# Maxima of attention scores searched by halves: three banks for the search, four for the weights, and a new order of joins and routes

## The chip, the cores and the metric

The kernel runs on one core of a Trainium2 chip. The metric is the device time of one execution in microseconds, the median of several runs. The core has an engine for matrix products (PE in the profile), a vector engine (DVE), a scalar engine for activations (ACT), a general engine (POOL) and a queue engine that issues transfers (SP).

## The reference

The input x is 4 sequences of 1024 tokens of width 128, in float32. Two layers are applied, each a sandwich of three steps with a layer norm ahead of every step:

```python
x = x + 0.5 * token_mix(layernorm(x))        # L0_ffn: shift by one token, sigmoid gate, squared relu
x = x + attention(layernorm(x))              # 16 heads of width 8, 4 key/value heads, rope, softmax over 1024 keys
x = x + 0.5 * token_mix(layernorm(x))
x = x + 0.5 * mixture(layernorm(x))          # shared expert and 8 experts of width 352, top 2 of 8
x = x + recurrence(layernorm(x))             # h[t] = -exp(log_a) * h[t-1] + b[t], scan over 1024 tokens
x = x + 0.5 * mixture(layernorm(x))
```

The softmax of the attention is `exp(s - max(s))` over the keys, divided by its sum.

## The kernel before

The stages run one after the other: load, token mix, projection (q, k, v), attention (`attention_stage`), what is left of its output projection, token mix, mixture 1, recurrence (`recurrence_stage`), mixture 2, output. The change touches three of them.

**Attention** (L674 to L1000) goes through 16 units (a sequence and a key/value head), each with 4 heads, 1024 queries and 1024 keys. A unit has two half units of 512 queries. Two passes are made over the scores. The first pass, `pass1` and `fill` at L812 to L826, computes for 128 queries of one head the scores against all 1024 keys: two matmuls ("sides") with 64 rows of the array each, of 512 keys each, into one tile of two PSUM banks (`s1_ps`, two such tiles). DVE takes the maximum of 1024 elements (`take_maximum`, L920 to L924). A half unit has 16 of these tiles. When all are there, DVE turns them into two rounded parts of minus the maximum (`split_maxima`, L926 to L935), PE transposes them (`turn_maxima`), ACT copies them (`copy_maxima`, L978) and SP puts them as extra rows beside the queries. The second pass, `scores` at L836 to L843, computes the scores again with keys on the partitions and queries along the row, less the maximum, into one of three banks (`st_ps`, `BANKS = 3`); ACT takes the exponent of each bank (L988), and `values` (L845 to L856) multiplies the weights of four heads with the values in a bank of its own (`pv_ps`).

The first pass of unit n+1 is woven into the second pass of unit n. The order of PE is written out by hand in `half_unit`, for each of 8 steps (`kt`, 128 keys): scores of head 0, a tile of the first pass, scores of head 1, scores of head 2, a tile of the first pass, (in step 1 the transpose of the maxima), scores of head 3, and then the values of the step before. PE takes its instructions in that order; a wait in front of one holds all behind it. The score of tile m waits until the exponent of tile m - 3 is done, and a tile of the first pass until the maximum two tiles earlier is done.

In the last unit there is no first pass left; the second slot of steps 1 to 12 holds the output projection of finished sequences (`widen`, `project`), which uses the two tiles of the first pass.

**Mixture** (`routed_stage`): tokens go in four groups of 1024. For a group DVE normalizes (`norm`), PE transposes (`turn_rows`), ACT copies (`copy_turned`), PE computes the router's logits (`logits`), DVE picks two experts and computes a slot for each token (`shift`, `first_choice`, `second_choice`, `place_rows`), and POOL scatters the rows into the slots by 64 indirect DMAs in all (L1581). The loop over the experts waits for the last scatter. The order on DVE for the first group was `norm(0)`, `shift(0)`, `norm(1)`, `first_choice(0)`.

**Recurrence** (`recurrence_stage`, L1662 on): for a sequence, `join(b)` on DVE adds the two expert rows of a token and takes statistics, `own.root` on ACT takes the square root, `finish(b)` on DVE makes the factors of the norm, then ACT normalizes chunks of 512 tokens, PE transposes and multiplies, ACT makes the drive (L1777), DVE scans (L1723), PE multiplies, DVE adds (L1729). The order on DVE was join 0, join 1, finish 0, finish 1, and join 2 and 3 ahead of the first and second scan; ACT took the roots of sequences 0 and 1 at once, and the other two after its chunks 1 and 2.

Of the kernel before, what the change touches and what calls it, by code (L numbers as in the profile page):

```python
# [673 lines left out]
def attention_stage(k, units):  # L674
# [4 lines left out]
    s = k.sems("s1_full s1_max st_full exp_done pv_done o_copied m_turned m_copied m_upper m_split "  # L679
# [8 lines left out]
    BANKS = 3  # L688
    SENT = 16 * G
    with ExitStack() as ctx:  # L690
        v2 = [k.sb(f"v2{j}", [P, KT, VW], ctx=ctx) for j in range(2)]
        maxima = k.sb("maxima", [P, 2, PAIRS, G // PAIRS, HT], ctx=ctx)
# [4 lines left out]
        s1_ps = [k.ps(f"s1{j}", [P, T], ctx) for j in range(2)]  # L697
# [3 lines left out]
        wide_ps, out_ps = ([s1_ps[j][:, c * CH:(c + 1) * CH] for c in range(2)] for j in range(2))  # L701
# [17 lines left out]
        def following(i, n, half):  # L719

            return (i, n, 1) if half == 0 else (i, n + 1, 0)

# [15 lines left out]
        def _(sp):  # L738
# [9 lines left out]
            def half_unit(i, n, half, before):  # L748
# [7 lines left out]
                if half == 1 and exists(i, n + 2):  # L756

                    sp.wait_ge(s["s1_full"], nth(u * 32 + 32))
                    units.load1(sp, u + 2, n % 2)
# [51 lines left out]
        def _(pe):  # L811
            def fill(n, half, m, into):  # L812

                t, r = m // G, m % G
                for side in range(2):
                    rows = slice(side * SIDE, (side + 1) * SIDE)
                    last = pe.matmul(into[:, side * CH:(side + 1) * CH],  # L817
                                     q1[n % 2][rows, half, head(r), t * P:(t + 1) * P],
                                     k1[n % 2][rows, :], start=True, stop=True)
                last.then_inc(s["s1_full"], 1)  # L820
# [44 lines left out]
            def project(c):  # L865
                pe.wait_ge(s["cols_ready"], nth(c + 1))
                after(pe, s["added"], c - 1)
                attended.project(pe, units.w, c, out_ps[c % 2]).then_inc(s["out_ready"], 1)

            def between(i, n, half, kt, tile):  # L870

                step = half * KT + kt
                if exists(i, n + 1):
                    pass1(i, n + 1, half, 2 * kt + tile)
# [6 lines left out]
            def half_unit(i, n, half, before):  # L881

                u = unit(i, n)
                if half == 0:
# [4 lines left out]
                    else:  # L889
                        pe.wait_ge(s["s1_max"], nth(U * 32))  # L890
# [17 lines left out]
            for half in range(2):  # L908
                for m in range(TILES):
                    if half and m == 4:  # L910
                        turn_maxima(0, 0, 0)
                    if half or m > 1:
                        pe.wait_ge(s["s1_max"], nth(half * TILES + m - 1))
                    fill(0, half, m, s1_ps[m % 2])
# [4 lines left out]
        def _(dve):  # L919
            def take_maximum(i, n, half, m):  # L920
                t, r = m // G, m % G
                dve.wait_ge(s["s1_full"], nth(unit(i, n) * 32 + half * TILES + m + 1))
                dve.reduce_max(maxima[:, half, r % 2, r // 2, t:t + 1], s1_ps[m % 2][:, :], AX.X)\  # L923
                   .then_inc(s["s1_max"], 1)  # L924

            def split_maxima(i, n, half):  # L926

                h = unit(i, n) * 2 + half
                dve.wait_ge(s["s1_max"], nth((h + 1) * TILES))
                after(dve, s["m_turned"], h)  # L930
                found = maxima[:, half, :, :, :].rearrange("p a g t -> p (a g t)")
                dve.tensor_scalar(minus[:, 0, :].bitcast(F32R), found, -1.0, None, ALU.mult).then_inc(s["m_upper"], 1)
                dve.wait_ge(s["m_upper"], nth(h + 1))
                dve.scalar_tensor_tensor(minus[:, 1, :].bitcast(F32R), found, -1.0, minus[:, 0, :],
# [18 lines left out]
            for c in range(attended.EARLY):  # L953
# [4 lines left out]
                attended.add(k, dve, c, out_ps[c % 2]).then_inc(s["added"], 1)  # L958
# [918 lines left out]
```

## Time and profile before

| | us |
|---|---|
| runs | 1531.56, 1529.36, 1530.41; median 1530.41 |
| profiled execution, its time | 1531.36 |
| its span in the trace | 1529.5 |
| PE busy | 1320.7 (86% of the span) |
| DVE busy | 1072.2 (70%) |
| ACT busy | 905.6 (59%) |
| POOL busy | 317.7 (21%) |

Times in the trace are counted from the start of the span. The attention stage lies between about 112 and 841 us. Between 178.23 and 600.26 us, in the middle of it, PE was busy 420.83 of 422.03 us, DVE 382.80 and ACT 345.03, and the granted clock of TensorE was 1.00, that is 2.4 GHz. Matmuls are pipelined and the records overlap, so that a busy PE need not be at its peak; a short wait can lie under the end of the record before it. An idle time in square brackets is that of the engine ahead of the instruction, with what ended it.

### The profile page before, as it was taken

The page shows a single profiled execution, that of the slowest core. Times are in us where ns is not written, and L with a number is a line of the kernel's source. Part 1 is how long each engine was busy: PE and PEld are TensorE (multiplying, and loading weights), DVE is VectorE, ACT ScalarE, POOL GpSimd, SP SyncE. Part 2 cuts the span into 40 slices and gives each one's busy share as a digit, 9 for nine tenths or more (in the row PEclk, how much of TensorE's full clock was granted, in tenths as well). Part 3 has the DMA queues.
Part 4 walks back from the last instruction along what each step waited for, and adds up shares of the span by engine and source line. Part 5 has one row for each costly group of instructions (what it writes and reads, how often), then busy time and mean ns, then how long its engine had stood idle before and what let it go on. Part 6 is the DMA issues. An engine that isn't in the chain of part 4 may idle for free. (4 is left out here: it accounts for less than half of the span.)

```text
span 1529.5 us, 30090 instructions
## 1 busy us (share of the span) xinstructions
PE 1320.7 (86%) x8000; PEld 776.9 (51%) x8001; DVE 1072.2 (70%) x1991; ACT 905.6 (59%) x2045; POOL 317.7 (21%) x335
## 2 busy tenths in 40 slices
PE   3767999999999999999998468979996479879993
PEld 2532333333333333333333355559996356579993
DVE  4639899999999999999972476745553766535554
ACT  5631788888888888888876454425453533335551
POOL 1250000000000000000000115744443007734442
PEclk9885999999999999999999688989998679989997
DMA  6964232322333333222210001122222101122225
GB/s 219 342 163 135 82 95 66 99 87 91 102 96 95 96 103 103 82 76 94 80 52 4 16 1 37 51 58 63 59 61 87 47 2 51 52 63 60 60 56 174
DMA packets 77638, 128.54 MB, mean 84 GB/s; under 512 B 17002, under 2 KB 54512, under 8 KB 75912
## 3 DMA queue, kind: packets, MB, share of 16 engines
q1 hardware_dynamic: 68864, 110.76, 24.0%
q0 software_dynamic: 8704, 16.93, 3.4%
q8 instruction: 34, 0.56, 0.2%
q14 instruction: 36, 0.29, 0.1%
HBM read 65.75 MB, written 62.40 MB: 84 GB/s over the span
## 5 line engine op out<-in xcount | busy, mean ns | idle before, releaser
L923 DVE TENSOR_REDUCE attend_maxima<-attend_s 128x1 f32<-128x1024 f32 x512 | 601.8, 1220 | 67.0 <-PE attend_s L817 64.2
L988 ACT ACTIVATE attend_weights<-attend_st 128x512 f32<-128x512 f32 x1024 | 531.9, 599 | 130.7 <-PE attend_st L842 127.7
L842 PE MATMUL attend_st<-mix_q,mix_k 64*128 64x512 f32 x1024 | 370.6, 448 | 3.3 <-ACT attend_weights L988 2.1
L842 PEld LDWEIGHTS attend_st<-mix_q,mix_k 64*128 64x128 f32 x1024 | 169.2, 185 | 326.6 <-ACT attend_weights L988 295.9
L817 PE MATMUL attend_s<-mix_k,mix_q 64*128 64x512 f32 x1024 | 311.6, 465 | 21.5 <-DVE attend_maxima L923 10.8
L854 PE MATMUL attend_pv<-attend_weights,attend_v 128*32 128x512 f32 x2048 | 274.2, 607 | 1.7
L1589 POOL DMA_INDIRECT results<-moe_y,moe_index x144 | 141.5, 982 | 186.9 <-DVE moe_y L1367 182.9
L1350 DVE TENSOR_TENSOR moe_hidden<-moe_silu,moe_up 128x352 f32<-128x352 f32 x144 | 75.1, 521 | 125.1 <-ACT moe_silu L1555 121.8
L1555 ACT ACTIVATE moe_silu<-moe_gate 128x352 f32<-128x352 f32 x144 | 66.8, 464 | 148.8 <-PE moe_up L1460 148.8
L817 PEld LDWEIGHTS attend_s<-mix_k,mix_q 64*128 64x128 f32 x1024 | 127.1, 191 | 53.1 <-DVE attend_maxima L923 31.9
L798 POOL COPY attend_v<-mix_values 128x256 f32 (+1 forms) x16 | 6.4, 400 | 608.7 <-PE attend_pv L854 608.4
L1483 PE MATMUL moe_down<-w_down,moe_ht 128*128 (+1 forms) x864 | 121.0, 276 | 0.1
L1483 PEld LDWEIGHTS moe_down<-w_down,moe_ht 128*128 128x128 f32 (+1 forms) x864 | 107.7, 191 | 1.3 <-issue 0.5
L1581 POOL DMA_INDIRECT regions<-mix_pairs,recur_moe_slot x64 | 61.6, 963 | 106.2 <-DVE recur_moe_slot L1277 87.9
L854 PEld LDWEIGHTS attend_pv<-attend_weights,attend_v 128*32 128x32 f32 x2048 | 40.8, 108 | 65.9 <-issue 36.7
L1581 POOL DMA_INDIRECT regions<-mix_pairs,mix_moe_slot x64 | 62.6, 978 | 56.1 <-DVE mix_moe_slot L1277 37.8
L1471 PE MATMUL moe_ht<-ident,moe_hidden 128*128 128x128 f32 (+1 forms) x432 | 71.3, 274 | 3.1 <-issue 2.4
L1357 DVE TENSOR_TENSOR moe_xt_lower<-moe_turn,moe_xt_upper 128x128 fp32r<-128x128 f32 x144 | 42.0, 292 | 37.9 <-ACT moe_xt_upper L1567 31.6
L1516 ACT ACTIVATE moe_sh_silu<-moe_gate 128x512 f32<-128x512 f32 (+1 forms) x48 | 28.6, 596 | 61.3 <-PE moe_up L1402 61.3
L1207 DVE TENSOR_TENSOR moe_sh_hidden<-moe_sh_silu,moe_up 128x512 f32<-128x512 f32 (+1 forms) x48 | 32.9, 685 | 40.3 <-ACT moe_sh_silu L1516 39.9
L1456 PE MATMUL moe_gate<-mix_upper_gate,moe_xt_upper 128*128 x144 | 59.8, 415 | 0.0
L1471 PEld LDWEIGHTS moe_ht<-ident,moe_hidden 128*128 128x128 f32 (+1 forms) x432 | 52.3, 136 | 10.8 <-issue 7.3
(218 smaller groups left out, 1809.4 us busy)
## 6 DMA issues: line engine op xcount, KB each, us to landing
regions<-filler SPq DMA_DIRECT2D x58, 585.0 KB, 4.7
mix_q<-query_halves SPq DMA_DIRECT2D x64, 256.0 KB
moe_rows<-regions SPq DMA_DIRECT2D x144, 65.0 KB, 1.8
mix_q<-query_halves SPq DMA_DIRECT2D x128, 64.0 KB
mix_pairs<-results SPq DMA_DIRECT2D x8, 1024.0 KB, 8.5
query_halves<-mix_q_parts SPq DMA_DIRECT2D x16, 256.0 KB, 6.4
mix_k<-key_halves SPq DMA_DIRECT2D x64, 64.0 KB
attended_sums<-attend_o_sb SPq DMA_DIRECT2D x128, 18.0 KB
```

The lines of the kernel that those rows point to most:

```text
L817: last = pe.matmul(into[:, side * CH:(side + 1) * CH], q1[n % 2][rows, half, head(r), t * P:(t + 1) * P], k1[n % 2][rows, :], start=True, ...
L842: pe.matmul(st_ps[m % BANKS][:, :], k2[n % 2][rows, kt * P:(kt + 1) * P], q2[n % 2][rows, half, g, :], start=True, stop=True).then_inc(s[" ...
L854: last = pe.matmul(pv_ps[head(r) * 32:(head(r) + 1) * 32, :], v2[n % 2][:, kt, :], weights[kt % 2][:, r, :], start=(kt == 0), stop=(kt == ...
L923: dve.reduce_max(maxima[:, half, r % 2, r // 2, t:t + 1], s1_ps[m % 2][:, :], AX.X)\
L988: act.activation(weights[kt % 2][:, r, :], st_ps[(kt * 4 + r) % BANKS][:, :], ACT.Exp, scale=SCALE)\
L1350: dve.tensor_tensor(hidden[j % 2][:, :], silu[j % 2][:, :], up_ps[j % 2][:, 0:F], ALU.mult)\
L1456: pe.matmul(out[j % 2][:, 0:F], xt_upper[j][:, :], upper, start=True, stop=False)
L1471: last = pe.transpose(ex_ht_ps[0:width, h, :], hidden[(j - 1) % 2][:, first:first + width], k.ident[:, :])
L1483: last = pe.matmul(down_ps[j % 2][:, 0:D], ht[j % 2][0:width, h, :], w["down"][0:width, ds(e, 1), h, :].rearrange("p a f -> p (a f)"), sta ...
L1555: act.activation(silu[j % 2][:, :], gate_ps[j % 2][:, 0:F], ACT.Silu).then_inc(x["ex_silu_done"], 1)
L1581: pool.indirect_dma_start(slots[:, :], bass.IndirectOffsetOnAxis(m["slot"][c][:, n:n + 1], 0), m["rows"][c][:, n, :], None).then_inc(scatt ...
L1589: pool.indirect_dma_start(results[:, :], bass.IndirectOffsetOnAxis(index[j][:, :], 0), y[j][:, :], None, bounds_check=B * T * CHOICES - 1, ...
```

## The change

In the attention the tile of the first pass is cut in two. Each side (512 keys) has a bank of its own, out of three (`KEY_BANKS`), and DVE takes the maximum of each half by itself, side 1 first. A half unit now has 32 halves of 512 in place of 16 tiles of 1024. The two maxima of a tile go to different places, and `split_maxima` begins with a new instruction that takes the larger of the two. The bank that this frees goes to the weights: `BANKS` is 4, and a score waits for the exponent four tiles earlier. `freed` says how many maxima must be done before a half may be filled: all up to the third before it. The output projection in the last unit has one bank in place of two tiles' halves (`out_ps`), so `project(c)` waits for the add of c - 1.

In the mixture `norm(1)` comes ahead of `shift(0)` on DVE, and `logits` waits for each of its two chunks by itself, ahead of that chunk's matmuls. In the recurrence each join is followed at once by its finish, the joins of sequences 2 and 3 come ahead of scans 0 and 2, their finishes ahead of scans 1 and 3, and the roots of sequences 1, 2 and 3 on ACT come after its steps -1, 1 and 3.

```diff
-    BANKS = 3
+    BANKS, KEY_BANKS = 4, 3
+    HALVES = 2 * TILES
...
-        s1_ps = [k.ps(f"s1{j}", [P, T], ctx) for j in range(2)]
+        s1_ps = [k.ps(f"s1{j}", [P, CH], ctx) for j in range(KEY_BANKS)]
...
+        def place_of(m, side):
+
+            return 2 * m + 1 - side
+
+        def freed(place):
+
+
+            return place + 1 - KEY_BANKS if place >= KEY_BANKS else (-1, 0, 0)[place]
...
-            def pass1(i, n, half, m):
-
-                pe.wait_ge(s["s1_max"], nth(unit(i, n) * 32 + half * TILES + m - 1))
-                fill(n, half, m, s1_ps[m % 2])
+            def pass1(i, n, half, m, side):
+
+                pe.wait_ge(s["s1_max"], nth(unit(i, n) * 2 * HALVES + half * HALVES + freed(place_of(m, side))))
+                fill(n, half, m, side)
...
-                back = (1, 0, 2)[m] if m < BANKS else BANKS - m - 1
-
-                after(pe, s["exp_done"], unit(i, n) * 64 + half * 32 - back)
+                after(pe, s["exp_done"], unit(i, n) * 64 + half * 32 + m + 1 - BANKS)
...
                 for kt in range(KT):
                     scores(i, n, half, kt, 0)
-                    between(i, n, half, kt, 0)
+                    between(i, n, half, kt, 0, 1)
+                    between(i, n, half, kt, 0, 0)
                     scores(i, n, half, kt, 1)
                     scores(i, n, half, kt, 2)
-                    between(i, n, half, kt, 1)
+                    between(i, n, half, kt, 1, 1)
+                    between(i, n, half, kt, 1, 0)
...
-                dve.reduce_max(maxima[:, half, r % 2, r // 2, t:t + 1], s1_ps[m % 2][:, :], AX.X)\
-                   .then_inc(s["s1_max"], 1)
+                for side in (1, 0):
+                    dve.wait_ge(s["s1_full"], nth(unit(i, n) * 2 * HALVES + half * HALVES + place_of(m, side) + 1))
+                    dve.reduce_max(maxima[:, half, side, r % 2, r // 2, t:t + 1],
+                                   s1_ps[place_of(m, side) % KEY_BANKS][:, :], AX.X).then_inc(s["s1_max"], 1)
...
+                dve.tensor_tensor(found[:, :], sides[0], sides[1], ALU.max).then_inc(s["m_found"], 1)
+                dve.wait_ge(s["m_found"], nth(h + 1))
...
+            norm(1)
             shift(0)
-            norm(1)
             first_choice(0)
...
             def logits(g):
-                pe.wait_ge(r["xt_ready"], g * 2 + 2)
                 wait_if(pe, r["counts_read"], g)
                 for j in range(GT):
+                    if j % TC == 0:
+                        pe.wait_ge(r["xt_ready"], g * 2 + j // TC + 1)
...
-            join(0)
-            join(1)
-            finish(0)
-            finish(1)
+            for b in range(2):
+                join(b)
+                finish(b)
             for n in range(CHUNKS + 1):
 
-                if 1 <= n < B - 1:
-                    finish(n + 1)
-                if n < B - 2:
-                    join(n + 2)
+                if n in (1, 3):
+                    finish(n // 2 + 2)
+                if n in (0, 2):
+                    join(n // 2 + 2)
...
                     own.root(act, sequence(0), 0)
-                    own.root(act, sequence(1), 1)
...
-                if 2 <= n + 3 < B:
-                    own.root(act, sequence(n + 3), n + 3)
+                if n in (-1, 1, 3):
+                    own.root(act, sequence((n + 3) // 2), (n + 3) // 2)
```

## Rows read from the trace of the kernel before

**Rows 1.** The page's costliest groups, DVE and ACT: busy, mean ns, idle before.
```profile
L923 DVE TENSOR_REDUCE attend_maxima<-attend_s 128x1 f32<-128x1024 f32 x512 | 601.8, 1220 | 67.0 <-PE attend_s L817 64.2
L988 ACT ACTIVATE attend_weights<-attend_st 128x512 f32<-128x512 f32 x1024 | 531.9, 599 | 130.7 <-PE attend_st L842 127.7
```
**Rows 2.** Timeline, one step: start us, length us, engine, line, operation, count, idle before.
```profile
606.78 0.50 PE L842 MATMUL attend_st<-mix_q,mix_k 64*128 64x512 f32 x1
606.79 0.73 PE L817 MATMUL attend_s<-mix_k,mix_q 64*128 64x512 f32 x2
...
607.32 2.07 ACT L988 ACTIVATE attend_weights<-attend_st 128x512 f32<-128x512 f32 x4 [0.54 <-PE attend_st L842]
...
607.57 2.36 DVE L923 TENSOR_REDUCE attend_maxima<-attend_s 128x1 f32<-128x1024 f32 x2 [0.25 <-PE attend_s L817]
607.97 0.18 PEld L842 LDWEIGHTS attend_st<-mix_q,mix_k 64*128 64x128 f32 x1 [0.41 <-ACT attend_weights L988]
...
608.40 1.06 PE L854 MATMUL attend_pv<-attend_weights,attend_v 128*32 128x512 f32 x8
...
609.39 0.49 PE L842 MATMUL attend_st<-mix_q,mix_k 64*128 64x512 f32 x1
```
**Rows 3.** Timeline, steps 0 and 1 of a half unit (from 195.18 and 197.78 us).
```profile
195.74 0.18 DVE L932 TENSOR_SCALAR attend_minus<-attend_maxima 128x16 fp32r<-128x16 f32 x1
195.95 0.18 DVE L934 SCALAR_TENSOR_TENSOR attend_minus<-attend_maxima,attend_minus 128x16 fp32r<-128x16 f32 x1
196.08 4.83 DVE L923 TENSOR_REDUCE attend_maxima<-attend_s 128x1 f32<-128x1024 f32 x4
...
198.92 0.28 PE L833 MATMUL attend_pv<-ident,attend_minus 128*32 128x128 f32 x1
199.13 0.49 PE L842 MATMUL attend_st<-mix_q,mix_k 64*128 64x512 f32 x1
199.33 0.27 ACT L978 ACTIVATE attend_minus_m<-attend_pv 32x128 f32<-32x128 f32 x1 [0.32 <-PE attend_pv L833]
```
**Rows 4.** Timeline, the first unit's maxima ahead of the loop.
```profile
113.76 18.19 DVE L923 TENSOR_REDUCE attend_maxima<-attend_s 128x1 f32<-128x1024 f32 x16 [6.57 <-PE attend_s L817]
...
115.04 0.29 PEld L817 LDWEIGHTS attend_s<-mix_k,mix_q 64*128 64x128 f32 x2 [1.61 <-DVE attend_maxima L923]
```
**Rows 5.** Timeline, the last unit: a step with projection, then steps without.
```profile
803.94 1.12 PE L658 MATMUL attend_s<-mix_q_parts,mix_k_parts 16*128 16x512 f32 x2
...
831.76 2.07 ACT L988 ACTIVATE attend_weights<-attend_st 128x512 f32<-128x512 f32 x4 [0.60 <-PE attend_st L842]
834.43 2.07 ACT L988 ACTIVATE attend_weights<-attend_st 128x512 f32<-128x512 f32 x4 [0.60 <-PE attend_st L842]
```
**Rows 6.** Groups by line, 905 to 935 us: a short reduction out of PSUM.
```profile
L1232 DVE TENSOR_REDUCE moe_one<-moe_ht 128x8 f32<-128x64 f32 x1 | 0.2, 224 | 6.1 <-PE moe_ht L1386 6.1
```
**Rows 7.** Timeline, the copy of the maxima, 20 half units apart.
```profile
178.23 0.27 ACT L978 ACTIVATE attend_minus_m<-attend_pv 32x128 f32<-32x128 f32 x1 [0.23 <-PE attend_pv L833]
...
600.26 0.27 ACT L978 ACTIVATE attend_minus_m<-attend_pv 32x128 f32<-32x128 f32 x1 [0.24 <-PE attend_pv L833]
```
**Rows 8.** Timeline, recurrence: ACT's roots and first chunks, and DVE's second scan.
```profile
1192.12 0.30 ACT L108 ACTIVATE root<-var,eps 128x8 f32<-128x8 f32 x1
...
1196.07 3.19 ACT L213 ACTIVATE recur_xn<-x,shift,rstd 128x128 f32<-128x128 f32 x8
...
1211.44 0.30 ACT L108 ACTIVATE root<-var,eps 128x8 f32<-128x8 f32 x1 [6.74 <-DVE var L103]
...
1214.46 1.28 DVE L1723 TENSOR_TENSOR_SCAN recur_state<-recur_decay,recur_state,recur_drive 128x512 f32<-128x512 f32 x1 [3.05 <-ACT recur_drive L1777]
```
**Rows 9.** Timeline, mixture 1: logits, the second norm, POOL's wait for group 1.
```profile
911.99 3.58 PE L1386 MATMUL moe_ht<-w_router,mix_moe_xt 128*128 128x8 f32 x16 [0.69 <-ACT mix_moe_xt L1499]
...
916.01 2.13 DVE L1226 TENSOR_SCALAR mix_pairs<-x,mean,rstd 128x128 f32<-128x128 f32 x8
...
948.74 0.95 POOL L1581 DMA_INDIRECT regions<-mix_pairs,mix_moe_slot  x1 [2.94 <-DVE mix_moe_slot L1277]
```

More of the change, by code:

```diff
@@ L700, in attention_stage @@
         maxima_ps = pv_ps[0:2 * G * HT, 0:P]
-        wide_ps, out_ps = ([s1_ps[j][:, c * CH:(c + 1) * CH] for c in range(2)] for j in range(2))
+        wide_ps, out_ps = [s1_ps[j][:, :] for j in range(2)], s1_ps[2][:, :]
         block = ctx.enter_context(nc.Block())
@@ L811, in _, with fill @@
         def _(pe):
-            def fill(n, half, m, into):
+            def fill(n, half, m, side):
                 t, r = m // G, m % G
[L815 to L820, printed above, removed]
-            def pass1(i, n, half, m):
-                pe.wait_ge(s["s1_max"], nth(unit(i, n) * 32 + half * TILES + m - 1))
-                fill(n, half, m, s1_ps[m % 2])
+                rows = slice(side * SIDE, (side + 1) * SIDE)
+                pe.matmul(s1_ps[place_of(m, side) % KEY_BANKS][:, :], q1[n % 2][rows, half, head(r), t * P:(t + 1) * P], k1[n % 2][rows, :],
+                          start=True, stop=True).then_inc(s["s1_full"], 1)
+            def pass1(i, n, half, m, side):
+                pe.wait_ge(s["s1_max"], nth(unit(i, n) * 2 * HALVES + half * HALVES + freed(place_of(m, side))))
+                fill(n, half, m, side)
             def turn_maxima(i, n, half):
@@ L866, in project, with between @@
                 pe.wait_ge(s["cols_ready"], nth(c + 1))
-                after(pe, s["added"], c - 1)
-                attended.project(pe, units.w, c, out_ps[c % 2]).then_inc(s["out_ready"], 1)
-            def between(i, n, half, kt, tile):
+                after(pe, s["added"], c)
+                attended.project(pe, units.w, c, out_ps).then_inc(s["out_ready"], 1)
+            def between(i, n, half, kt, tile, side):
                 step = half * KT + kt
                 if exists(i, n + 1):
-                    pass1(i, n + 1, half, 2 * kt + tile)
+                    pass1(i, n + 1, half, 2 * kt + tile, side)
+                elif side:
+                    return
                 elif tile == 1 and 1 <= step <= 2 * attended.EARLY:
@@ L911, in _ @@
                         turn_maxima(0, 0, 0)
-                    if half or m > 1:
-                        pe.wait_ge(s["s1_max"], nth(half * TILES + m - 1))
-                    fill(0, half, m, s1_ps[m % 2])
+                    for side in (1, 0):
+                        if half or place_of(m, side) >= KEY_BANKS:
+                            pe.wait_ge(s["s1_max"], nth(half * HALVES + freed(place_of(m, side))))
+                        fill(0, half, m, side)
             run(pe, half_unit)
@@ L921, in take_maximum @@
                 t, r = m // G, m % G
-                dve.wait_ge(s["s1_full"], nth(unit(i, n) * 32 + half * TILES + m + 1))
-                dve.reduce_max(maxima[:, half, r % 2, r // 2, t:t + 1], s1_ps[m % 2][:, :], AX.X)\
-                   .then_inc(s["s1_max"], 1)
+                for side in (1, 0):
+                    dve.wait_ge(s["s1_full"], nth(unit(i, n) * 2 * HALVES + half * HALVES + place_of(m, side) + 1))
+                    dve.reduce_max(maxima[:, half, side, r % 2, r // 2, t:t + 1],
+                                   s1_ps[place_of(m, side) % KEY_BANKS][:, :], AX.X).then_inc(s["s1_max"], 1)
             def split_maxima(i, n, half):
                 h = unit(i, n) * 2 + half
-                dve.wait_ge(s["s1_max"], nth((h + 1) * TILES))
+                dve.wait_ge(s["s1_max"], nth((h + 1) * HALVES))
                 after(dve, s["m_turned"], h)
-                found = maxima[:, half, :, :, :].rearrange("p a g t -> p (a g t)")
-                dve.tensor_scalar(minus[:, 0, :].bitcast(F32R), found, -1.0, None, ALU.mult).then_inc(s["m_upper"], 1)
+                sides = [maxima[:, half, side, :, :, :].rearrange("p a g t -> p (a g t)") for side in range(2)]
+                dve.tensor_tensor(found[:, :], sides[0], sides[1], ALU.max).then_inc(s["m_found"], 1)
+                dve.wait_ge(s["m_found"], nth(h + 1))
+                dve.tensor_scalar(minus[:, 0, :].bitcast(F32R), found[:, :], -1.0, None, ALU.mult).then_inc(s["m_upper"], 1)
                 dve.wait_ge(s["m_upper"], nth(h + 1))
-                dve.scalar_tensor_tensor(minus[:, 1, :].bitcast(F32R), found, -1.0, minus[:, 0, :],
+                dve.scalar_tensor_tensor(minus[:, 1, :].bitcast(F32R), found[:, :], -1.0, minus[:, 0, :],
                                          ALU.mult, ALU.subtract).then_inc(s["m_split"], 1)
@@ L957, in _ @@
                 dve.wait_ge(s["out_ready"], nth(c + 1))
[L958 removed]
+                attended.add(k, dve, c, out_ps).then_inc(s["added"], 1)
                 chunk_sums(k, dve, s["added"], nth(c + 1), c)
```

9 lines of the change are left out of this document (5 added, 4 removed).

## The prediction

> **What bounds the kernel now.** I read the page's costliest groups first, then the waits of the attention stage, then the timeline of one step there, because half of the span is that stage and it repeats one pattern. DVE and ACT both show idle time ahead of their main instruction, 67.0 and 130.7 us, and both put it down to PE [rows 1]. So neither is the bound, and PE, though always covered by records, is late for both. The timeline of a step tells why [rows 2]. Take the score of head 0 at 606.78 as the step's zero. Its exponent starts at 0.54. It is 0.60 long (599 ns [rows 1]), so it ends at 1.14, and the score of head 3, which needs that very bank, starts at 1.19 (607.97, with 0.41 us of waiting for ACT). The values follow 0.43 later, at 1.62, because they use the array in another shape and have to let it run empty. The next score of head 0 comes 0.99 after them, at 2.61. That is a closed circle: score 0, exponent 0, score 3, values, score 0. It is 0.54 + 0.60 + 0.05 + 0.43 + 0.99 = 2.61 us long, and the rows repeat after 2.61. DVE is busy for 2.36 of it and ACT for 2.07. Eight steps would be 20.9; the copies of the maxima stand 20 half units apart at 178.23 and 600.26, so a half unit is 21.10 [rows 7].
>
> **The fourth bank of the weights** takes the exponent out of this circle: score 3 then waits for the exponent four tiles back, which ended before the step began. This wait is really gone, and nothing on ACT can bring it back: four exponents take 2.07 us [rows 2]. Without any other wait PE would be through with its two pairs of fills and scores after 0.82 and would come to the values at 1.25, a step of 2.24; the next bound would be DVE.
>
> **Three banks for the halves.** What DVE needs: a reduction of 64 elements out of PSUM takes 224 ns [rows 6], one of 1024 takes 1220 [rows 1], so an element costs 1.04 ns and one of 512 takes about 0.69 from start to end. Back to back, 16 reductions last 18.19 us, one per 1.131 us ((18.19 - 1.22) / 15) [rows 4]; less 512 elements, one half per 0.60 us. Four halves make 2.40 a step, against 2.26 for two whole tiles. Both bounds (0.69 long, 0.60 apart) are interpolations between a shorter and a longer reduction, and I trust them to 0.02; the unknown cost at its lowest would be 0.60 from start to end, like the exponent of the same shape.
>
> Now the order. A step fills halves p0 and p1 beside score 0, p2 and p3 after score 2, and p3 may be filled only when the maximum of the third before it is done, which is p0 of the same step. Behind p3 in PE's order stand score 3, the values and the whole next step. So the new wait stands at the very place of the old one. Walk it: p0 goes to the other half of the array's rows beside score 0, so it is ready when score 0 is, and DVE starts on it at 0.55. It ends at 1.24. PE wakes 0.06 after the end of a reduction (113.76 + 1.22 = 114.98, and the load at 115.04 [rows 4]), so p3 and score 3 start at 1.30, the values at 1.73, the next score 0 at 2.72. DVE goes on with p1, p2 and p3, the last from 2.35 to 3.04, that is up to 0.32 in the next step, and is idle again until 0.55. It can't make the circle shorter by being ahead: it has nothing to work on, since p0 stands behind the values. The new step is 0.55 + 0.69 + 0.06 + 0.43 + 0.99 = 2.72 us, 0.11 more than before. At the lowest price of a half it is 2.63; at the highest, with the 0.60 in place of 0.54 between score and exponent that the last steps show [rows 5], 2.78.
>
> **The first step of a half unit.** DVE splits the maxima there. Before, this lay under its slack: it had two whole tiles of 1024 ahead, and PE did not wait for it. Now p0's maximum is in the circle. The split starts 0.04 after the last maximum at 0.32, its instructions are 0.21 apart and the next reduction 0.13 after the last of them [rows 3]; with the new instruction there are three. So DVE starts p0 at 0.32 + 0.04 + 0.21 + 0.21 + 0.13 = 0.91, ends at 1.60, and p3 goes at 1.66: a step of 3.08.
>
> **The second step.** The transpose of the maxima stands between p3 and score 3, and the values of this step wait until ACT has copied it. p3 at 1.30, transpose at 1.73 (0.43, the change of shape), copy 0.41 after the transpose's start and 0.27 long [rows 3], so until 2.41, values at 2.46, next score at 3.45. It was about 2.95 before in the half unit of [rows 3].
>
> A half unit is then 6 x 2.72 + 3.08 + 3.45 = 22.85 in place of 21.10, 1.75 more. Thirty half units have fills: **+52.5 us**. Ahead of the loop DVE takes the first unit's maxima at its full rate: 64 x 0.60 in place of 32 x 1.131 and a longer split, **+2.4**. In the last unit there are no fills. Steps 1 to 12 hold a projection of 1.12 us between scores 2 and 3 [rows 5], which hides exponent 0, so the fourth bank gives nothing; the last three steps, 2.67 apart, can go at ACT's rate of 2.07: **-1.8**. The single bank of the projection costs nothing: the add it waits for is two steps old.
>
> The Trainium skill (Perfetto Trace Analysis, Optimizing Scalar/DVE Operations) says that where DVE isn't saturated but causes bubbles elsewhere, splitting its instructions may let work be completed sooner. In this trace the bubble ahead of score 3 is ACT's [rows 2], so the split meets none; it makes one. By that rule the step would fall to DVE's 2.40, the second rival below.
>
> **Recurrence.** Join and finish of sequence 0 now come ahead of join 1. Root 0 ends at 1192.42, the finish takes 0.5, so the first norm starts at 1192.95 and not at 1196.07: -3.1 [rows 8]. Root 3 stood ahead of ACT's third chunk and held it for 6.74 us until join 3, and for that the second scan waited 3.05 [rows 8]. It now stands behind two more chunks. Both gains together would be 6.2, but DVE still has four joins of 4.9 us to do, and finish 1 and 2 now wait for roots that stand behind a norm on ACT. Walking DVE's order gives a fifth scan 4.6 earlier; I take **-4.5**, bounds -3.1 and -6.2.
>
> **Mixtures.** The first group's logits wait for the second chunk's copy: 0.69 us that the split wait gives back, as the first half can start at once [rows 9]. `norm(1)` (2.13) moves into DVE's idle time of 6 us ahead of `shift(0)`; before, it stood between the shift and the first choice, where only the exponent's 0.5 had to be waited for, so 1.6 more. POOL's 64 scatters start 2.3 earlier. They are paced by slots that PE's and DVE's work behind the first group delivers (2.94 us of waiting at 948.74 [rows 9]), and all of that starts earlier too. Two mixtures: **-4.6**, bounds 0 and -4.6.
>
> **Sum.** 52.5 + 2.4 - 1.8 - 4.5 - 4.6 = +44.0. The profiled execution took 1531.36 (span 1529.5), so 1575.4; it stands 0.95 above the median of the runs, so 1574.4 as a median. With a step of 2.63 it is 22 less, 1552; with 2.78, 14 more, 1589.
>
> **Rivals.** First, a lighter price: half a reduction costs DVE no more than the exponent costs ACT, and the transpose hides better than I think. The circle is then 2.63 or less and only the two odd steps of a half unit pay: about 1536 to 1552. For it: nothing but that no row shows a reduction of 512. Chance 0.10, with what lies between it and no change.
>
> Second, the other side: DVE sets the step. From PE's release of p3 to the next p0 ready are 0.43 + 0.99 + 0.55 = 1.97 us, and DVE has p1, p2 and p3 to do in it, 1.80 less 0.06. If PE's way were 0.23 shorter (values that need not wait for an empty array, or a p0 ready earlier), DVE would never run dry, and a step would take 2.40 and a half unit 8 x 2.40 + 0.66 for the split = 19.9, 1.2 less than before: -36, and with the other parts 1486. For it: the idle 0.25 of DVE [rows 2] is what the change aims at. Against: 0.43 and 0.99 are the same in every step that I looked at. Chance 0.14.
>
> Third, worse: PE now idles 0.3 us in each step, where it was covered before. Where the granted clock falls to 1.2 GHz the array's 0.43 + 0.99 would double; in one step of ten that makes 24 x 1.4 = 34 us more, an estimate, 1609. Against it: the clock is at 2.4 GHz in the last unit too, where PE was busy for nine tenths. Chance 0.07.
>
> **Chances.** My own case, a half unit of 22.1 to 23.4 us, 1552 to 1590, has 0.69. The range of 1543 to 1592 leaves out the second and third rival and the lower end of the first. A measurement of this kernel tells about 0.2% from no change. Faster by more than that: 0.16 (the second rival and a little of the first). Within it: 0.03. Slower: 0.81.
>
> **What would show it.** In the changed kernel's timeline the load of the last fill in a step should wait for DVE, about 0.3 us, and no score for ACT; the steps should be 2.72 apart, the copies of the maxima 22.85; a reduction 0.69 long, with DVE idle 0.23 ahead of the first of each step. If the scores still wait for ACT, or the steps are at 2.4 with DVE without idle time, the circle is drawn wrong. The first norm of the recurrence should come 3 us earlier after its first join, and POOL's first scatter 2.3 earlier after the mixture's first norm.

## The result and the profile after

| | before | after |
|---|---|---|
| runs, us | 1529.36 to 1531.56 | 1591.67 to 1595.50 |
| median | 1530.41 | 1592.9 |
| profiled execution, its span | 1529.5 | 1589.8 |
| PE, DVE, ACT busy | 1320.7, 1072.2, 905.6 | 1315.8, 1110.0, 908.5 |

The changed kernel is slower, by a ratio of 1.0412 [1.0398, 1.0426]. The forecast was 1574.4 with a range up to 1592. The sign came true, and so did the wait that was to bring the loss; 62.5 us were added and not 44, and the time lies just outside the range. In the spans, where the working was made, it is 60.3 against 44; the other 2 us are where the two profiled executions stand in their runs (0.95 above the median before, 1.2 below it after).

The first rows are the page's costliest groups of the changed kernel, as in [rows 1]: busy time, mean ns of one, idle time ahead of them.

```profile
L935 DVE TENSOR_REDUCE attend_maxima<-attend_s 128x1 f32<-128x512 f32 x1024 | 634.2, 682 | 97.0 <-PE attend_s L827 96.9
L1002 ACT ACTIVATE attend_weights<-attend_st 128x512 f32<-128x512 f32 x1024 | 534.8, 600 | 168.2 <-PE attend_st L848 164.1
L827 PE MATMUL attend_s<-mix_k,mix_q 64*128 64x512 f32 x1024 | 394.1, 470 | 96.0 <-DVE attend_maxima L935 86.9
```

DVE and ACT both idle 30 to 38 us longer than in [rows 1], again because of PE. New is the third row: PE stands 96 us ahead of the fills, nearly all of it for DVE's maxima. One step shows where. The next rows are the timeline of a step of the changed kernel, as [rows 2] were before: start, length, engine, line, operation, count, idle time before.

```profile
611.02 0.50 PE L848 MATMUL attend_st<-mix_q,mix_k 64*128 64x512 f32 x1
...
611.55 2.06 ACT L1002 ACTIVATE attend_weights<-attend_st 128x512 f32<-128x512 f32 x4 [0.75 <-PE attend_st L848]
611.59 2.48 DVE L935 TENSOR_REDUCE attend_maxima<-attend_s 128x1 f32<-128x512 f32 x4 [0.34 <-PE attend_s L827]
...
612.33 0.18 PEld L827 LDWEIGHTS attend_s<-mix_k,mix_q 64*128 64x128 f32 x1 [0.78 <-DVE attend_maxima L935]
612.34 0.49 PE L827 MATMUL attend_s<-mix_k,mix_q 64*128 64x512 f32 x1 [0.35 <-DVE attend_maxima L935]
612.41 0.18 PEld L848 LDWEIGHTS attend_st<-mix_q,mix_k 64*128 64x128 f32 x1
...
612.84 1.06 PE L860 MATMUL attend_pv<-attend_weights,attend_v 128*32 128x512 f32 x8
613.84 0.18 PEld L848 LDWEIGHTS attend_st<-mix_q,mix_k 64*128 64x128 f32 x1 [0.84 <-ACT attend_weights L1002]
```

Take the score of head 0 at 611.02 as zero. DVE starts on p0 at 0.57 and needs 0.68; the fourth fill, p3, goes at 1.32, with 0.35 us of waiting for DVE. Up to here every number is within 0.02 of the forecast's (0.55, 0.69, 1.30). No score waits for an exponent any more (the 0.84 in the last row is the weight loader's idle time beside the values' matmuls, not PE's). But score 3 is loaded at 612.41, 0.08 after the load of the fill at 612.33, where the forecast let both start together. The values follow 0.43 later and the next score of head 0 at 613.84: a step of 2.82 us, not 2.72. Over ten steps the values are 2.81 to 2.83 apart, 2.815 in the mean.

The half unit: the timeline of ACT, the copies of the maxima, 18 half units apart (as [rows 7]), and the changed split with the first step around it.

```profile
182.96 0.27 ACT L992 ACTIVATE attend_minus_m<-attend_pv 32x128 f32<-32x128 f32 x1 [0.84 <-PE attend_pv L841]
...
604.06 0.27 ACT L992 ACTIVATE attend_minus_m<-attend_pv 32x128 f32<-32x128 f32 x1 [0.83 <-PE attend_pv L841]
```
```profile
598.97 0.49 PE L848 MATMUL attend_st<-mix_q,mix_k 64*128 64x512 f32 x1
...
599.24 0.17 DVE L944 TENSOR_TENSOR attend_found<-attend_maxima 128x16 f32<-128x16 f32 x1
...
599.45 0.17 DVE L946 TENSOR_SCALAR attend_minus<-attend_found 128x16 fp32r<-128x16 f32 x1
...
599.66 0.18 DVE L948 SCALAR_TENSOR_TENSOR attend_minus<-attend_found,attend_minus 128x16 fp32r<-128x16 f32 x1
...
599.75 2.48 DVE L935 TENSOR_REDUCE attend_maxima<-attend_s 128x1 f32<-128x512 f32 x4
...
602.01 0.49 PE L848 MATMUL attend_st<-mix_q,mix_k 64*128 64x512 f32 x1
...
605.38 0.50 PE L848 MATMUL attend_st<-mix_q,mix_k 64*128 64x512 f32 x1
```

A half unit takes (604.06 - 182.96) / 18 = 23.39 us, where 22.85 was forecast and 21.10 was the case before. Step 0 takes 3.04 here, with DVE's start on p0 at 0.78 of the step where 0.91 was forecast, and step 1 takes 3.37. Between the values of eight half units step 1 takes 3.38 or 3.46 in one half of a unit and 3.56 in the other, 3.49 in the mean, and step 0 3.01.

Where the time went, by the same mark in both traces (after minus before, us):

| stretch | forecast | measured |
|---|---|---|
| first unit's maxima | +2.4 | +2.4 |
| from there to the last copy of maxima (792.15, 861.46) | +52.5 | +66.9 |
| last unit (last copy of sums 837.68, 905.80) | -1.8 | -1.2 |
| mixture 1 (first norm to POOL's last scatter) | -2.3 | -3.2 |
| recurrence (first join to the next norm) | -4.5 | -3.7 |
| mixture 2 and the end | -2.3 | -0.8 |

These sum to 60.4; the span says 60.3, and 0.1 lies between the sums and the mixture.

### The profile page after: what moved, and what is told of

It is laid out like the page before. It is cut to its first block and busy times, and to the rows that moved or that the text cites. A ratio compares the mean times of both kernels' runs of the same rounds, so it can differ in the third digit from the quotient of the medians.

```text
span 1589.8 us, 31490 instructions
## 1 busy us (share of the span) xinstructions
PE 1315.8 (83%) x8000; PEld 765.1 (48%) x8001; DVE 1110.0 (70%) x2535; ACT 908.5 (57%) x2045; POOL 317.6 (20%) x335
## 5 line engine op out<-in xcount | busy, mean ns | idle before, releaser
L935 DVE TENSOR_REDUCE attend_maxima<-attend_s 128x1 f32<-128x512 f32 x1024 | 634.2, 682 | 97.0 <-PE attend_s L827 96.9
L827 PE MATMUL attend_s<-mix_k,mix_q 64*128 64x512 f32 x1024 | 394.1, 470 | 96.0 <-DVE attend_maxima L935 86.9
L827 PEld LDWEIGHTS attend_s<-mix_k,mix_q 64*128 64x128 f32 x1024 | 178.8, 191 | 224.5 <-DVE attend_maxima L935 211.8
L1576 ACT ACTIVATE moe_ht<-moe_ht 128x256 f32<-128x256 f32 x144 | 54.6, 379 | 5.7 <-PE moe_ht L1486 5.5
```

Source lines behind the costliest of these rows:

```text
L827: pe.matmul(s1_ps[place_of(m, side) % KEY_BANKS][:, :], q1[n % 2][rows, half, head(r), t * P:(t + 1) * P], k1[n % 2][rows, :], start=True, ...
L935: dve.reduce_max(maxima[:, half, side, r % 2, r // 2, t:t + 1], s1_ps[place_of(m, side) % KEY_BANKS][:, :], AX.X).then_inc(s["s1_max"], 1)
```

## The experiments

All were timed beside the kernel before on the same chip, which gave 1530.42 to 1531.18 there. Spans and steps are those of each kernel's profiled execution.

**The parts of the change.** First the attention as before, with the new recurrence and the new mixtures.

```diff
-    BANKS, KEY_BANKS = 4, 3
+    BANKS = 3
...
-                for side in (1, 0):
-                    dve.wait_ge(s["s1_full"], nth(unit(i, n) * 2 * HALVES + half * HALVES + place_of(m, side) + 1))
-                    dve.reduce_max(maxima[:, half, side, r % 2, r // 2, t:t + 1],
-                                   s1_ps[place_of(m, side) % KEY_BANKS][:, :], AX.X).then_inc(s["s1_max"], 1)
+                dve.wait_ge(s["s1_full"], nth(unit(i, n) * 32 + half * TILES + m + 1))
+                dve.reduce_max(maxima[:, half, r % 2, r // 2, t:t + 1], s1_ps[m % 2][:, :], AX.X)\
+                   .then_inc(s["s1_max"], 1)
```

> Attention as before, recurrence and mixtures as changed. My theory: the loss is wholly in the attention, and the other two parts gain what the marks in the changed kernel's trace show, 3.2 (mixture 1), 3.7 (recurrence) and 1.5 (mixture 2), 8.4 us: about 1522. Rival: those gains come from where the stages start after a longer attention, or are lost again at the end of a stage: within 2 us of 1530.

Measured: 1522.55 us, ratio 0.9944 [0.9927, 0.996], span 1521.3, and the half unit is back at 21.11. So all of the loss is the attention's, and the version without it beats both kernels, by 8 us and by 70.

Then the recurrence alone, on the kernel before:

```diff
-            join(0)
-            join(1)
-            finish(0)
-            finish(1)
+            for b in range(2):
+                join(b)
+                finish(b)
...
```

> The kernel before with the changed recurrence alone. From the marks in the changed kernel's trace: -3.7, 1526.7. My forecast walked it at -4.5. If the marks mislead (the gain would belong to the first group of mixture 2): 1530.

Measured: 1528.72, ratio 0.9988 [0.9978, 0.9997]. The gain is 1.7 where 3.7 was expected. Its profiled execution is the slowest of its ten, and there only 1.1 is gained from the first join to the next norm. The same code gained 3.7 in the changed kernel and 2.4 in the first experiment (52.70 us, from 1182.12 to 1234.82, in place of 55.09). The windows of two traces, a third of the stage each, show a difference: busy time of PE, PE's weight loads, DVE, ACT and POOL, then the granted clock (as a share of 2.4 GHz), DMA share and GB/s. First the recurrence alone, then the changed kernel.

```profile
1186.70:1204.70 18.00, 5.66 (x16) 2.68 (x16) 15.05 (x52) 10.46 (x24) 0.00 (x0) 0.59 0.29 91
1204.70:1222.70 18.00, 13.27 (x66) 11.45 (x67) 14.77 (x40) 9.14 (x20) 0.00 (x0) 0.69 0.00 1
1222.70:1240.60 17.90, 13.32 (x96) 11.26 (x94) 13.91 (x38) 6.07 (x11) 0.00 (x0) 0.98 0.00 0
```
```profile
1250.57:1268.57 18.00, 6.73 (x16) 3.21 (x16) 15.08 (x51) 10.41 (x24) 0.00 (x0) 0.50 0.30 94
1268.57:1286.57 18.00, 13.21 (x85) 11.10 (x86) 15.48 (x42) 10.57 (x24) 0.00 (x0) 0.88 0.00 0
1286.57:1301.94 15.37, 10.78 (x78) 8.96 (x76) 13.02 (x37) 4.44 (x8) 0.00 (x0) 0.94 0.00 1
```

In the middle third the clock was 0.69 in the one and 0.88 in the other, and PE got through 66 matmuls in the one and 85 in the other in nearly the same busy time. It is the timeline of DVE that pays for it; its scans 4 and 5, first in the recurrence alone, then in the changed kernel:

```profile
1219.37 1.28 DVE L1722 TENSOR_TENSOR_SCAN recur_state<-recur_decay,recur_state,recur_drive 128x512 f32<-128x512 f32 x1 [0.25 <-DVE shift L115]
1224.23 1.23 DVE L1722 TENSOR_TENSOR_SCAN recur_state<-recur_decay,recur_drive 128x512 f32<-128x512 f32 x1 [1.43 <-ACT recur_drive L1775]
```
```profile
1283.10 1.28 DVE L1737 TENSOR_TENSOR_SCAN recur_state<-recur_decay,recur_state,recur_drive 128x512 f32<-128x512 f32 x1 [0.25 <-DVE shift L115]
...
1285.79 1.21 DVE L1737 TENSOR_TENSOR_SCAN recur_state<-recur_decay,recur_drive 128x512 f32<-128x512 f32 x1
```

Up to the fourth scan both are the same after the first join's start: 1219.37 - 1186.65 = 32.72 and 1283.10 - 1250.57 = 32.53. The fifth comes 4.86 after the fourth in the one and 2.69 in the other. In the one the clock rose earlier, to 0.94 from 1198.65 to 1201.65, but it fell back to 0.50, and once more from 1216.65 to 1222.65, just ahead of the fifth scan; in the other it rose once, from 1271.57 on, and stayed. The nine traces with this order in the recurrence fall into three groups by the clock of the middle third: 51.4 us at 0.88 (three kernels), 52.5 to 52.7 at 0.81 (three), 53.2 to 54.0 at 0.69 to 0.70 (three). So the part is worth 1.1 to 3.7 us, by the clock that PE is granted there. Why it differs from kernel to kernel is open, and the clock is not all: with the old order the stage takes 55.09 at 0.81 in the kernel before, and 54.67 at 0.70 in the kernel with only the split wait that follows.

The mixtures alone, and of them the split wait alone:

```diff
-            shift(0)
             norm(1)
+            shift(0)
...
-                pe.wait_ge(r["xt_ready"], g * 2 + 2)
...
+                    if j % TC == 0:
+                        pe.wait_ge(r["xt_ready"], g * 2 + j // TC + 1)
```

> The kernel before with the change's two edits in the mixtures alone: norm(1) ahead of shift(0), and the logits' wait taken chunk by chunk. With the attention of before and all the other edits the time was 1522.55, with the recurrence's edits alone 1528.72. My theory, by the marks in the traces (mixture 1 gives 3.9 to 4.6, mixture 2 1.5 to 2.4): 1524.0 to 1525.5, so that the parts add up to the 8 us. Rival: the mixtures gain what the recurrence did not, then 1522.5 or lower and the recurrence is worth nothing. If the gain of mixture 2 hung on how the recurrence ends, it would be 1527.

> The kernel before with the logits' wait taken chunk by chunk, and nothing else. My theory: POOL's first scatter comes 0.7 us earlier in each of the two mixtures, so 1.4 us in all, 1529.0. Rival: the second half of the logits then waits for the copy of its chunk and ends as late as before, so nothing is gained, 1530.4. The order of the norm would then be worth all of the mixtures' gain.

Measured: both edits 1526.8, ratio 0.9967 [0.9955, 0.998]; the split wait alone 1528.72, ratio 0.9986 [0.9977, 0.9995]. Beside the 1531.18 of the kernel before in these runs the gain of both is 4.4 by the medians, 5.1 by the ratio; the time is 1.3 above the expected 1524.0 to 1525.5. The split wait gives 2.1 to 2.5 of it, with an interval from 0.8 to 3.5. The timeline of mixture 1 divides more sharply. These are the first norm and POOL's first scatter, with the split wait alone, then with both edits.

```profile
907.92 2.14 DVE L1226 TENSOR_SCALAR mix_pairs<-x,mean,rstd 128x128 f32<-128x128 f32 x8 [0.53 <-PEq L241]
...
925.38 1.16 POOL L1582 DMA_INDIRECT regions<-mix_pairs,mix_moe_slot  x1 [32.35 <-DVE mix_moe_slot L1277]
```
```profile
907.72 2.14 DVE L1226 TENSOR_SCALAR mix_pairs<-x,mean,rstd 128x128 f32<-128x128 f32 x8 [0.53 <-PEq L241]
...
910.02 2.14 DVE L1226 TENSOR_SCALAR mix_pairs<-x,mean,rstd 128x128 f32<-128x128 f32 x8
...
923.55 1.16 POOL L1582 DMA_INDIRECT regions<-mix_pairs,mix_moe_slot  x1 [30.72 <-DVE mix_moe_slot L1277]
```

From norm to scatter it was 18.52 us before (907.15 to 925.67), it is 17.46 with the split wait and 15.83 with both: 1.06 for the wait (0.69 forecast), 1.63 for the norm (1.6 forecast). The parts by the ratios, 1.8 for the recurrence and 5.1 for the mixtures, make 6.9 of the 8.6 of both together; the difference is within their intervals.

**What makes the step 0.1 too long.** Score 3 has a wait of its own, for the exponent four tiles back, which ended long ago. Two kernels ask whether its 0.08 us are real. In the first, score 3 goes ahead of the fourth fill.

```diff
                     between(i, n, half, kt, 1, 1)
+                    scores(i, n, half, kt, 3)
                     between(i, n, half, kt, 1, 0)
...
-                    scores(i, n, half, kt, 3)
```

> The changed kernel with score 3 ahead of the fourth fill in each step. The circle (first half filled, its maximum, fourth fill, values, next step) stays, but score 3, which starts 0.08 us after the fourth fill in the trace, is out of it: six steps of a half unit shorter by 0.08, step 0 too, step 1 not (there the values wait for the copy of the maxima): steps of 2.73 and 7 x 0.08 x 30 = 17 us less, about 1576. Rival: the 0.08 is what PE's queue needs to start again after any wait, and stands then between the fourth fill and the values: 1593 as it was.

Measured: 1575.62, ratio 1.0288 [1.0271, 1.0305], span 1574.8. A step is 2.73 us, a half unit 22.95. That is nearly the forecast for the change itself: without the 0.08 the circle closes where it was drawn. Step 0 did not get shorter (3.03 to 3.07), though it was expected to: DVE comes from the splitting of the maxima there and starts on p0 at 0.90 of the step, where it was 0.78. Of the 15.0 us between the spans 13.5 lie between the first and the last copy of the maxima. The last unit, where the edit moves score 3 too, gives 2.1 more (42.2 in place of 44.3), and 0.6 is lost elsewhere. So the agreement of the whole time with the expected 1576 is closer than that of its parts.

In the second, the order stays, score 3 has no wait, and score 2 waits for what score 3 needs.

```diff
-                after(pe, s["exp_done"], unit(i, n) * 64 + half * 32 + m + 1 - BANKS)
+                if r < 3:
+                    after(pe, s["exp_done"], unit(i, n) * 64 + half * 32 + m + (r == 2) + 1 - BANKS)
```

> The changed kernel, but score 3 has no wait of its own; score 2 waits for the exponent that score 3 needs, which has long been done. If the 0.08 us between the fourth fill and score 3 is what PE needs for that wait, the steps are 2.735 and the whole 7 x 0.08 x 30 = 17 us less, 1576. If it is the time between any two instructions when PE's queue starts again after a wait: 1593.

Measured: 1585.9, ratio 1.0372 [1.0354, 1.0389], runs from 1579.87 to 1589.82; the profiled execution is the fastest of them, span 1578.0. Its timeline of a step:

```profile
611.90 0.50 PE L849 MATMUL attend_st<-mix_q,mix_k 64*128 64x512 f32 x1
...
612.46 2.48 DVE L936 TENSOR_REDUCE attend_maxima<-attend_s 128x1 f32<-128x512 f32 x4 [0.25 <-PE attend_s L827]
...
613.21 0.18 PEld L827 LDWEIGHTS attend_s<-mix_k,mix_q 64*128 64x128 f32 x1 [0.76 <-DVE attend_maxima L936]
...
613.21 0.18 PEld L849 LDWEIGHTS attend_st<-mix_q,mix_k 64*128 64x128 f32 x1
...
613.63 0.16 PEld L861 LDWEIGHTS attend_pv<-attend_weights,attend_v 128*32 128x32 f32 x8 [0.24 <-ACT attend_weights L1003]
...
614.63 0.18 PEld L849 LDWEIGHTS attend_st<-mix_q,mix_k 64*128 64x128 f32 x1 [0.84 <-ACT attend_weights L1003]
```

Fill and score 3 now start together at 613.21, and a step is 2.73, a half unit 22.97. So the 0.08 us are the price of a wait that is already met, on the instruction behind one that has just been woken. In the profiled executions the two kernels have the same steps and nearly the same half units. The median of this one, though, is 10 us above that of the first and above its own expectation of 1576, and 6 above its own profiled execution. Its four times follow the granted clock, as the mean of the whole execution: 1579.87 at 0.931, 1585.8 at 0.927, 1586.0 at 0.926, 1589.82 at 0.925. In which stretch the slower ones lose it, and why more often in this kernel, stays open; by the runs alone the edit gave 7 of the 17 us, by the trace 11.8.

**The banks.** There are seven for scores and fills, and eight tiles between two blocks of values, so one must wait for a bank filled in the same step. First the other division: four banks for the halves, three for the weights, with the score's wait of before.

```diff
-    BANKS, KEY_BANKS = 4, 3
+    BANKS, KEY_BANKS = 3, 4
...
-            return place + 1 - KEY_BANKS if place >= KEY_BANKS else (-1, 0, 0)[place]
+            return place + 1 - KEY_BANKS
...
```

> The changed kernel, halves searched one by one, but with four banks for them and three for the weights. Theory of the circle: the fourth fill no longer waits for the first half of its own step, and the exponent's circle of before is back: steps of 2.61, half units of about 21.1 to 21.3, and the whole at 1522 plus 2.4 for the first unit, 1524 to 1531. Rival, that the splitting itself costs (DVE has four reductions of 0.60 and a longer split in place of two of 1.13): the steps stay at 2.8, 1590.

Measured: 1534.5, ratio 1.0033 [1.002, 1.0047], span 1531.0. Timeline of a step:

```profile
611.58 0.49 PE L850 MATMUL attend_st<-mix_q,mix_k 64*128 64x512 f32 x1
...
612.11 2.07 ACT L1004 ACTIVATE attend_weights<-attend_st 128x512 f32<-128x512 f32 x4 [0.54 <-PE attend_st L850]
...
612.76 0.18 PEld L850 LDWEIGHTS attend_st<-mix_q,mix_k 64*128 64x128 f32 x1 [0.43 <-ACT attend_weights L1004]
...
613.19 1.07 PE L862 MATMUL attend_pv<-attend_weights,attend_v 128*32 128x512 f32 x8
614.18 0.18 PEld L850 LDWEIGHTS attend_st<-mix_q,mix_k 64*128 64x128 f32 x1 [0.84 <-ACT attend_weights L1004]
```

The old wait is back, 0.43 for ACT, and with it the old step of 2.60. DVE searches halves here too, and idles only 22.7 us ahead of them in the whole trace. So halves as such cost the step nothing; it is that p3 waits for a half of its own step. What stays above the kernel before are the longer split (DVE is behind after it, a fill of step 1 waits 0.41 us for DVE where it was 0.16, and a half unit takes 21.36, so 30 x 0.26 = 7.8) and the first unit's 2.4, together 10.2; the spans' difference to the first experiment is 9.7 (1531.0 - 1521.3). The median is 3.5 above the upper end of the expectation; the ten executions run from 1532.38 at a mean clock of 0.930 to 1539.87 at 0.925.

Here a rule can be weighed. The Trainium skill (Perfetto Trace Analysis, Optimizing Scalar/DVE Operations) says that breaking up instructions of an unsaturated DVE may let work be completed sooner where it causes bubbles elsewhere. No run here shows a gain by it: with four banks for the halves the step stayed where it was, since its bubble was ACT's. The same section puts DVE's overhead for an access to PSUM at about 125 ns busy per instruction and twice that as profiled. This trace shows less: between 1024 and 512 elements, 1.131 us [rows 4] and 0.598 us each back to back leave 0.065 for the instruction, and 682 ns less 512 x 1.04 leave 0.15 in its record.

Then three banks for each, again with the score's wait of before:

```diff
-    BANKS, KEY_BANKS = 4, 3
+    BANKS, KEY_BANKS = 3, 3
...
```

> The changed kernel with three banks for the weights again and one bank of PSUM left empty. The circle: score 3 would have waited for exponent 0 until 1.19 us after the step's start, and the fourth fill ahead of it waits until 1.31 anyway, so the fourth weight bank is worth nothing: 1593, within 2 us. Rival: the fourth bank does shorten the steps, and the loss would be larger without it, up to 0.05 x 240 = 12 us more.

Measured: 1594.21, ratio 1.0422 [1.0404, 1.0439], half unit 23.44. The eighth bank can stay empty and nothing changes (1592.9 with it): the fourth bank of the weights is worth nothing while the fourth fill sets the step.

**Which of the halves sets it.** Two kernels shorten one of the four maxima of a step to 256 keys; they leave 256 of its 512 keys out of the maximum. p0 first, then p2 (with 2 in place of 0).

```diff
-                                   s1_ps[place_of(m, side) % KEY_BANKS][:, :], AX.X).then_inc(s["s1_max"], 1)
+                                   s1_ps[place_of(m, side) % KEY_BANKS][:, 0:CH // 2 if place_of(m, side) % 4 == 0 else CH], AX.X)\
+                       .then_inc(s["s1_max"], 1)
```

> The changed kernel, but the maximum of the first half of each step is taken over 256 of its 512 keys (the other 256 are left out of the search). The circle: this maximum is in it, so a step is shorter by the whole 256 x 1.04 = 0.27 us and comes to 2.55; 240 steps make -64, the first unit -4: about 1525. If DVE's whole work sets the step: the same -0.27, so this run is to be read beside the next one, in which a reduction outside the circle is cut.

> The changed kernel, but the maximum of the third half of each step is taken over 256 of its 512 keys (the other 256 are left out of the search). The circle: this maximum is not in it, so DVE is idle 0.27 us longer and seven steps of a half unit stay at 2.815; only step 0, where the split of the maxima stands behind the last reduction, is 0.27 shorter (30 x 0.27 = 8), and the first unit 4: about 1581. If DVE's whole work sets the step: -0.27 in all 240 steps, 1525.

Measured: short p0 1528.1, ratio 0.998 [0.9964, 0.9995], runs from 1521.89 to 1532.64, half unit 21.27. Short p2 1583.72, ratio 1.0349 [1.0328, 1.037], half unit 23.17. Their timelines, first with p0 short, then with p2 short:

```profile
611.44 0.50 PE L848 MATMUL attend_st<-mix_q,mix_k 64*128 64x512 f32 x1
...
612.01 2.22 DVE L935 TENSOR_REDUCE attend_maxima<-attend_s 128x1 f32<-128x256 f32 x4 [0.34 <-PE attend_s L827]
...
612.57 0.18 PEld L848 LDWEIGHTS attend_st<-mix_q,mix_k 64*128 64x128 f32 x1
...
614.00 0.49 PE L848 MATMUL attend_st<-mix_q,mix_k 64*128 64x512 f32 x1
```
```profile
612.28 0.50 PE L848 MATMUL attend_st<-mix_q,mix_k 64*128 64x512 f32 x1
...
612.85 2.22 DVE L935 TENSOR_REDUCE attend_maxima<-attend_s 128x1 f32<-128x512 f32 x4 [0.60 <-PE attend_s L827]
...
615.09 0.50 PE L848 MATMUL attend_st<-mix_q,mix_k 64*128 64x512 f32 x1
```

DVE's four maxima take 2.22 us in both, so its work was cut by the same 0.26. With p0 short the step falls to 2.55, by just that much. With p2 short it stays at 2.81 and DVE only idles longer, 0.60 in place of 0.34. DVE's work of a step doesn't set the pace; the one maximum in the circle does. That p2 still gives 0.2 a half unit is step 0, where DVE is behind after the split (2.73 to 2.83 there). The median with p0 short is about 3 us above its expectation. Its times too follow the mean clock, from 1521.89 at 0.930 to 1532.64 at 0.923, and its profiled execution, 1532.59 at 0.925, shows one place: from 793.7 to 810.7, at the start of the last unit, the granted clock is 0.50, and that unit takes 51.2 us in place of the changed kernel's 44.3. PE had been idle for 1.13 us just before, but in the changed kernel it was idle as long at the same place (from 859 to 860) and the clock stayed at 1.00, so the cause is open.

## Why the prediction came out too low

- **What bounded the kernel before**, the circle through exponent 0 and score 3: right. Where the banks brought that wait back (four for the halves), the step was 2.60 again.
- **The fourth bank takes the exponent out, the third maximum before brings the wait back in the same place:** right, and shown by four runs: three and three banks change nothing, a short p0 takes its 0.26 off each step, a short p2 doesn't, and four banks for the halves restore the old step.
- **The duration of a half**, interpolated: 0.69 long and 0.60 apart, measured 0.682 and 0.598 (32 halves in a row took 19.22 us, and (19.22 - 0.682) / 31 = 0.598). The start at 0.55 was measured at 0.57.
- **The failed step** is in the walk of the step: "PE wakes 0.06 after the end of a reduction, so p3 and score 3 start at 1.30". p3 does; score 3 comes 0.08 later, since it has a wait of its own. I had taken the fourth bank's wait as gone, and it was only met. The term "0.55 + 0.69 + 0.06 + 0.43 + 0.99" lacks it: 2.72 against 2.815. Over 6 steps and 30 half units that is 0.095 x 180 = 17 us, of which the table's second row shows 14.4 (66.9 - 52.5). The 28 half units in the middle of it grew by 2.29 each and not by 1.75, which makes 15.1. The two intervals at their ends grew by 1.35 and 0.47, less than the 1.75 that each of 30 was given, and the stretch ahead of them by 1.0. With 0.6 less gained in the last unit, 0.8 in the recurrence and 0.6 in the mixtures, that is the miss of 16.3 in the spans. The step that was read ahead of the prediction held no example: there score 3 itself was the one that was woken.
- **Steps 0 and 1 of a half unit:** forecast 3.08 and 3.45, measured 3.01 and 3.49 in the mean. The sum agrees by errors that cancel: step 0 holds the missed 0.08 too, and DVE's earlier start on p0 (0.78 for 0.91) made up for it. The walk did not see that step 1 takes 3.38, 3.46 or 3.56 by the half unit.
- **First unit** +2.4, as forecast. **Last unit** -1.2 for -1.8.
- **Recurrence:** right in sign; its size was not fixed by the waits it was built from. I gave -4.5 in bounds of -3.1 to -6.2. It gave 3.7 in the changed kernel and 1.1 alone, outside the bounds: they were made from waits, with PE's times taken as given, and the traces show these to move with the granted clock.
- **Mixtures:** the start of the scatters was well cut (-2.7 for -2.3), and mixture 1 gave 3.2. In mixture 2 the last scatter came 1.45 earlier, and 0.65 of it was lost again up to the end, by a cause that stays open. The two together gave 4.0 for 4.6.
- **Range:** its ends were built from the price of a half, which was certain enough, and not from what could be missing between two instructions of PE. The high end of 1589 for the step used 2.78, less than what came.
- **Rivals:** none came. Outside step 0, where the forecast had it too, DVE's whole work never set the step. The granted clock stayed at 1.00 from 180 us to the end of the attention, though PE idled 0.35 us in each step; the one long fall, with p0 short, came in a kernel with shorter steps. The lighter price would have needed a half of 0.60 from start to end, and it took 0.68.

## What to carry to other kernels

When a buffer is moved from one pair of engines to another, draw the circle for both: which instruction in PE's fixed order waits for something begun in the same round, and how long is what it waits for. Here a fourth bank for ACT took a wait of 0.41 us away, and the same bank missing on DVE's side put a costlier one in its place (score 3 at 1.40 of the step in place of 1.19), though DVE was idle in every step. A maximum of half the size helps only if the bank that it gives back early is the one that the circle needs. And test the parts apart: the reordered joins and routes were a gain of 8 us, hidden under a loss of 68.

## What the runs showed of the hardware

- A wait that is already met is not free behind an instruction that has just been woken: 0.08 us between the loads of the fourth fill and of score 3, in every step; gone when the wait is taken off score 3 or stands where PE isn't waiting.
- Taking that wait out of the way gave 0.08 us in each of some 180 steps: 0.42 to 0.44 us a half unit, 12 to 15 us between the spans of 1590 us. Steps with the splitting of the maxima gained nothing.
- The same reorder in the recurrence was worth 1.1 us at a granted clock of 0.69 in its middle third, 2.4 at 0.81 and 3.7 at 0.88.
- Executions of one kernel can differ by 10 us, and in three kernels the longer ones are those with the lower mean clock (0.925 in place of 0.931 in the second of the two kernels that ask for the 0.08 us). In the profiled one with p0 short, 17 us at 1.2 GHz stand at the start of the last unit, which takes 6.9 us longer.
- The step with the transpose of the maxima takes 3.38 or 3.46 in one half unit and 3.56 in the next, regularly; the kernel before has the same pattern, from 2.76 to 2.96. The cause is open.
